# Index loads on a signal of their own, a wait for stores moved to GpSimd, and gathers spread in time, in a two-layer graph network

### What is the reference?

```python
edge_index = jnp.stack([src, dst])               # row = src, col = dst
h = jnp.maximum(_layernorm(x), 0.0)
# layer 0
deg = jnp.bincount(row, length=n)
deg_inv_sqrt = jnp.where(deg > 0, rsqrt(deg), 0.0)
msg = (deg_inv_sqrt[row] * deg_inv_sqrt[col])[:, None] * h[col]
x = x + relu(segment_sum(msg, row, n) @ W.T + b)
# layer 1
h = jnp.maximum(_layernorm(x), 0.0)
edge = concatenate([h[src], h[dst], edge_feat], axis=-1)
m = relu(relu(edge @ W1 + b1) @ W2 + b2) @ W3 + b3
update = segment_sum(m, dst, n) / jnp.maximum(segment_sum(1, dst, n), 1.0)[:, None]
x = x + h + update
```

### What does the change do?

G's stores are signalled by a semaphore that outlives the first block, and GpSimd waits for it ahead of its gathers in the second block, where SyncE waited at the end of the first. The gathers of a super-block, issued in a row before, are each held until eight more windows have been built (the first twelve) or multiplied. In the edge network the index load has a semaphore of its own, which GpSimd's gathers wait for; it is issued before the wait for the clearing of the feature buffers, the clearing moves from GpSimd to VectorE, and the zeros of the counts are loaded after the first pair's loads.

```diff
+        g_saved = sem("g_saved")
+        G_SAVES = 3 + len(PARTS)
...
                 sp.wait_ge(zeroed, ZEROS * 16)
                 sp.wait_ge(rel_saved, 16)
-                sp.wait_ge(g_saved, 48 + 16 * len(PARTS))
...
+                    GW_STEP = 8
+                    pool.wait_ge(g_saved, 16 * G_SAVES)
                     for k in range(NS):
-                        if k > 1:
-                            pool.wait_ge(unit_made, (k - 1) * SB_WINDOWS)
                         for i in range(ROUND):
                             at = k * ROUND + i
+                            if k == 0:
+                                wait_past(pool, built, i * GW_STEP)
+                            else:
+                                wait_past(pool, unit_made, (k - 1) * SB_WINDOWS + i * GW_STEP)
                             pool.indirect_dma_start(gw[0:ROWS, k % 2, i, :], None, g_tab,
...
-            PAIR_LOADS = 3
+            PAIR_LOADS = 2
...
+                idx_loaded = [sem(f"idx_loaded{j}", ctx) for j in range(PAIRS)]
...
                 def _(sp):
-                    sp.wait_ge(ef_zero, 1)
-                    sp.dma_start(cnt_acc[:, :], zero_b[:, 0:2 * NPP // P].bitcast(F32)).then_inc(cnt_zero, 16)
...
-                        sp.dma_start(idx[j][:, :], src_col[:, bass.ds(q * GROUP, 2 * GROUP)]).then_inc(pair_loaded[j], 16)
+                        sp.dma_start(idx[j][:, :], src_col[:, bass.ds(q * GROUP, 2 * GROUP)]).then_inc(idx_loaded[j], 16)
+                        if isinstance(q, int) and q == 0:
+                            sp.wait_ge(ef_zero, 1)
...
                         node_rows(q + 1, s + 1)
+                        if isinstance(q, int) and q == 0:
+                            sp.dma_start(cnt_acc[:, :], zero_b[:, 0:2 * NPP // P].bitcast(F32)).then_inc(cnt_zero, 16)
...
                 def _(pool):
-                    for j in range(PAIRS):
-                        last = pool.memset(ef[j][:, :], 0.0)
-                    last.then_inc(ef_zero, 1)
-
                     def step(q, s):
-                        pool.wait_ge(pair_loaded[s // 2], slot_count(q, s, 16 * PAIR_LOADS))
+                        pool.wait_ge(idx_loaded[s // 2], slot_count(q, s, 16))
...
+                    for j in range(PAIRS):
+                        last = dve.memset(ef[j][:, :], 0.0)
+                    last.then_inc(ef_zero, 1)
                     for s in range(UNROLL):
                         last = dve.memset(cnt_col[s][:, :], 0.0)
```

More of the change, by code:

```diff
@@ L360, in build_gnn @@
             g_ready = sem("g_ready", ctx)
-            g_saved = sem("g_saved", ctx)
             ids_copied = sem("ids_copied", ctx)
@@ L722, in _ @@
                         pool.memset(w[:, :], 0.0).then_inc(w_zero, 1)
+                    GW_STEP = 8
+                    pool.wait_ge(g_saved, 16 * G_SAVES)
+                    assert ROUND * GW_STEP < SB_WINDOWS and ROUND * GW_STEP < (LAG - 1) * ROUND
                     for k in range(NS):
-                        if k > 1:
-                            pool.wait_ge(unit_made, (k - 1) * SB_WINDOWS)
                         for i in range(ROUND):
                             at = k * ROUND + i
+                            if k == 0:
+                                wait_past(pool, built, i * GW_STEP)
+                            else:
+                                wait_past(pool, unit_made, (k - 1) * SB_WINDOWS + i * GW_STEP)
                             pool.indirect_dma_start(gw[0:ROWS, k % 2, i, :], None, g_tab,
```

### Where does the old version spend its time?

The page is one execution under the profiler, slowest core; times in us unless marked ns, Lnnn a source line. Parts: engine busy times, 40 slices in busy tenths (PEclk is TensorE's granted clock), DMA queues, the critical chain, the costliest instruction groups (busy, mean ns, idle before and its releaser), DMA issues. The chain is left out here.

```text
span 6553.5 us, 150180 instructions
## 1 busy us (share of the span) xinstructions
PE 5434.9 (83%) x42716; PEld 4477.6 (68%) x42717; DVE 3820.2 (58%) x10358; ACT 1726.5 (26%) x2888; POOL 3283.2 (50%) x3418
## 2 busy tenths in 40 slices
PE   3886999999999876878878778888777877787788
PEld 3873888888888764666666666666666666666666
DVE  9999999999999654443444444444444344434433
ACT  1226555555555322111111111111111111111110
POOL 1001000000001124777777777777777777777775
PEclk9999999999999987888888888888888889888887
DMA  6005777777777643333333333333333333333333
GB/s 157 10 0 179 268 269 266 270 269 268 268 270 267 229 123 103 83 85 83 83 85 83 83 85 83 84 84 83 85 84 83 84 85 83 85 83 83 85 83 61
DMA packets 496558, 852.93 MB, mean 130 GB/s; under 512 B 267036, under 2 KB 295934, under 8 KB 496086
## 3 DMA queue, kind: packets, MB, share of 16 engines
q1 hardware_dynamic: 391495, 640.81, 31.0%
q0 software_dynamic: 104960, 210.78, 13.2%
HBM read 579.37 MB, written 271.78 MB: 130 GB/s over the span
## 5 line engine op out<-in xcount | busy, mean ns | idle before, releaser
L1371 POOL DMA_INDIRECT p_got<-p_tab,idx_d x3136 | 2970.8, 947 | 961.3 <-issue 865.5
L1361 DVE TENSOR_TENSOR h<-z,nb 128x512 f32<-128x512 f32 x784 | 542.2, 692 | 1601.0 <-PE z L1337 1595.2
L1357 ACT ACTIVATE h<-z,b_col 128x512 f32<-128x512 f32 x784 | 538.9, 687 | 3412.0 <-PE z L1502 3359.7
L1331 PEld LDWEIGHTS z<-ident_f,p_got 128*128 128x128 f32 x3136 | 416.3, 162 | 1388.2 <-DMA p_got<-p_tab,idx_d 1248.6
L817 PE MATMUL a_ps<-tile_r,pair_l 128*128 128x288 bf16 x6272 | 1209.2, 288 | 84.0 <-DVE tile_r L871 74.2
L871 DVE TENSOR_SCALAR tile_r<-iota_r,key_r,dst_i 128x576 bf16<-128x576 f16 x3136 | 1173.7, 431 | 138.8 <-PE a_ps L817 113.0
L1331 PE MATMUL z<-ident_f,p_got 128*128 128x128 f32 x3136 | 600.1, 323 | 788.2 <-DMA p_got<-p_tab,idx_d 787.9
L838 PE MATMUL out_ps<-gw,a_got 121*128 121x144 bf16 x13716 | 1237.2, 225 | 9.8 <-DVE big L885 6.6
L797 ACT CAST stage<-a_ps 128x576 uint16<-128x576 f32 x1568 | 1001.0, 639 | 730.2 <-PE a_ps L817 707.0
L838 PEld LDWEIGHTS out_ps<-gw,a_got 121*128 121x128 fp8e4 x13716 | 1000.4, 97 | 128.6 <-issue 23.9
L1337 PEld LDWEIGHTS z<-w_sb,h 128*128 128x128 f32 x6272 | 1042.4, 235 | 57.9
(11 more groups left out here) (172 smaller groups left out, 2939.0 us busy)
## 6 DMA issues: line engine op xcount, KB each, us to landing
a_got<-a_tab SPq DMA_DIRECT2D x396, 576.0 KB
a_tab<-stage SPq DMA_DIRECT2D x392, 576.0 KB, 3.1
rel<-rel_row SPq DMA_DIRECT2D x392, 192.0 KB
p_got<-p_tab,idx_d POOLq DMA_INDIRECT x3136
ef<-in_edge_t SPq DMA_DIRECT2D x392, 64.0 KB
q_win<-q_tab SPq DMA_DIRECT2D x784, 24.0 KB
a_tab<-big SPq DMA_DIRECT2D x22, 567.0 KB
q_tab<-q_out SPq DMA_DIRECT2D x14, 672.0 KB, 4.7
```

Of the source, the lines that this page charges most:

```text
L1331: pe.matmul(out_tile, p_rows[:, j, :], ident_f[:, :], start=False, stop=False, is_transpose=True, skip_group_check=True)
L1357: return act.activation(h1[:, :], z1[:, :], ACT.Relu, bias=b1_col[:, 0:1])
L1361: return dve.tensor_tensor(h2[:, :, :], z2[:, :, :], nb2[:, :].unsqueeze(1).to_broadcast([P, GROUP, H]), ALU.max)
L1371: pool.indirect_dma_start(p_rows[:, j, :], None, p_tab, bass.IndirectOffsetOnAxis(idx[:, j:j + 1], 0)).then_inc(landed, 16)
```

### How long did it take before?

| what | value |
|---|---|
| time, median of 3 runs | 6550.95 us (6549.51 to 6552.35) |
| the profiled execution's own time; its span | 6555.28 us; 6553.5 us |
| busy: TensorE, VectorE, ScalarE, GpSimd | 83%, 58%, 26%, 50% of the span |
| 540 to 655 us (windows are built): VectorE | 115.00 of 115 us |
| 655 to 1000 us (windows are built and multiplied): TensorE | 343.44 of 345 us |
| 798 to 815 us (a super-block's twelve gathers run): TensorE | 16.90 of 17 us |
| 781 to 798 us (no gather runs): TensorE | 16.95 of 17 us |
| 2600 to 6430 us (edge network): TensorE, GpSimd | 3071.66, 2897.81 of 3830 us |
| gathers of P: count, busy, mean of one | 3136, 2970.8 us, 947 ns |

### What was predicted before the run?

VectorE was taken to bound window building and GpSimd the edge network. Savings of 6.3 + 5.3 + 0.5, about 12 us or 0.18%, gave a likeliest time of 6538.5 us, range 6531 to 6546.

### Did it help?

Run time stayed within half a per cent, down by 0.43%.

The changed kernel took 6522.41 us (median of 4 runs, 6520.58 to 6525.71) beside 6551.65 us before (6549.51 to 6554.92): a ratio of 0.9957, 95% interval 0.9945 to 0.9968. It is faster by 29 us; the forecast was 12.5, and its range ended at 6531.

The account below looks back on a forecast made before the run.

Parts of the forecast that it names:

- two borders: Starts of the window-building stage and of the edge network, claimed to carry the change: 6.3 us and 5.3 us saved.
- the spreading of the gathers: Window-building stage: spreading G's gathers brings 0 to 1 us, counted as 0.5, as TensorE was busy 16.90 of 17 us.
- the rest of the time should stay: Whole kernel outside the two borders: no change in time was expected there.
- The first border: From G's stores into window building: engines start about 0.5 us behind the last store's issue, near 511 us; 6.3 us saved.
- the slow case: One-hot table's early saves queue behind G's stores, TensorE's clock drops in the edge network: 6565 us; slower by over 0.2%: 0.05.
- GpSimd's own wait for the stores: Window-building stage: this wait costs nothing, as node rows are not needed before 653 us.
- The second border: Into the edge network: index load issued near 2552.1 us, needing 4.2 us to the first gather; 5.3 us saved, perhaps 6.
- GpSimd's gathers pace this stage: Edge network: GpSimd sets the pace, TensorE never holding it up over 0.3 us, so an earlier first gather moves the stage.
- The way to the other side: Strongest way to a slower kernel: early one-hot saves queue, TensorE's lower clock delays edge-network gathers; 6565 us, slower by over 0.2%: 0.05.

### Why was the prediction wrong?

**The main cause.** More than half of the gain, 15.9 us of 29.6 in the traces, came from where GpSimd's prefix sum runs: 25 us of small operations on one partition that add up the counts of extra work of the 784 groups. It stands behind the last gather of G's rows in GpSimd's program and is in no line of the diff. In the kernel before it ran from 2136.6 to 2161.6 us, while VectorE built the one-hot factors of the last windows. Factor operations were held until GpSimd's operation was over, their mean rose from about 425 to 1044 ns, VectorE was busy without a gap, and TensorE got 94 and 69 matmuls done in stretches that otherwise hold 158. With the gathers spread, the last one comes some 84 us later in this stage, the prefix sum starts behind VectorE's last factor, and there is nothing left to delay. Delaying the prefix sum alone, in the kernel before, made it 15.4 us faster (6533.64 beside 6549.08 us); putting it back early in the changed kernel, with the gathers still spread, left 15 us of the 29 (6534.09 us).

A part of the 15.9 us was paid at TensorE's lower clock. It fell only with these stalls: with the prefix sum behind the builds it stayed at 1.00. From 2163.0 to 2166.0 us the prefix sum was over, the granted clock was 0.57 and then 0.50, and TensorE did 24 matmuls; at a clock of 1.00, with 158 in 13.30 us, some 36 would be the estimate. How much of the loss under the prefix sum is the clock's is not separated.

**The step that failed.** The forecast added up the gains at two borders, into the building of windows and into the edge network, and 0.5 us for the spreading of the gathers, 0 to 1 us, since TensorE had been busy 16.90 of 17 us while twelve of them ran in a row; "the rest of the time should stay". The reading of the gathers holds: from the moment when ten of the twelve super-blocks of windows are multiplied to the last built window it took 100.7 us with the gathers in a row and only the prefix sum delayed, and 100.7 with the gathers spread; in the stretch of 1467 us before that, the spreading changed 0.4 us. What failed is that the rest would stay: a wait put ahead of instructions also delays all that follows them on that engine, and what followed the last gather was put at nothing without a reason. The stretch that the forecast read, 798 to 815 us, held gathers only. The trace of the kernel before shows the cost from 2134 to 2160 us, with VectorE busy 13.30 of 13.30 us at half of its instructions.

**The first border: the mechanism right, the size 1.3 us too large.** The forecast was 6.3 us from no longer waiting for G's stores to land (its own figures, 517.48 less 510.45 and 0.5, give 6.5; and its sum of 12.1 gives 6538.9 us and not 6538.5). The next stage did start 0.53 us behind the last issue, as assumed, and 6.5 us came of it (517.48 - 498.57 = 18.9 us from the first store to the start, then 511.86 - 499.45 = 12.4). But 5.0 us were left at the first multiplication: by the trace, SyncE's weight loads and the first save of the one-hot table came late behind G's stores, and ScalarE waited 2.60 us. The forecast had named that queueing, but only as part of the slow case. GpSimd's own wait for the stores, 6.17 us, held up nobody. With SyncE's wait put back the stretch took 154.6 us again.

**The second border: the mechanism right, the size 1.6 us too small.** The forecast was 5.3 us, perhaps 6, from gathers of the edge network that wait for their indices alone. The term that was too small is the way from the index load to the gather: 4.2 us had been taken from a gather that also waited for the feature load, and by itself it took 2.62 us. So the first gather came 6.9 us earlier; the 1.98 us that the ninth gather waited for the second pair's indices took some of that back. With the edge network's part alone undone the kernel took 6526.09 us, about 6 more by the distance to the kernel before. That GpSimd's gathers pace this stage, so that their start moves its end, is in keeping with 3992.0 us from the first gather to the end before and 3991.5 after; that these agree to 0.5 us is in part luck, as the six traces differ by up to 9 us there.

**The way to the other side.** The forecast's slow case wanted early saves that queue and a lower TensorE clock in the edge network. The queueing came and cost about 1.5 us; the granted clock from 2600 to 6430 us was 0.88 before and 0.87 after.

### What carries over to other kernels?

A wait that moves work of one engine moves all the work behind it in that engine's program: look at what follows, and at what the other engines do both where it ran and where it will run. An engine with much idle time is not free to use: here GpSimd's small operations held VectorE's, which shows not as a wait but as more busy time with fewer instructions, so compare the duration of the same operation between stretches, one by one and not by the mean alone. A load whose signal is shared with later loads hides its own latency; take the distance to its user from a case where it came alone.

### What did the runs show of the hardware?

While GpSimd ran a chain of tensor operations on a single partition (additions of mostly 1.5 to 1.9 us, with copies of mostly 0.2 to 0.4 us between), VectorE's tensor-scalar operations on 128x576 elements took 1044 ns in the mean instead of 425; the same 1044 ns came back when the chain was moved to another place. Each one was either held until an operation of GpSimd was over (up to 1.94 us) or took 0.42 to 0.53 us. Of five tensor-tensor operations with both inputs in SBUF one was held so, for 2.06 us, and four took 0.41 to 0.45. Tensor-tensor operations with one input in PSUM were not held: 592 ns beside the chain moved early and 600 beside the chain held late, against 596 without it. GpSimd paid as well: its chain took 25.0 us beside the builds and 24.0 after them, its ten additions 1582 and 1520 ns in the mean. While GpSimd issued twelve indirect gathers instead (798 to 815 us), VectorE's tensor-scalar operations took 431 ns against 424 from 781 to 798 us. The Trainium skill, in "SBUF — State Buffer", section "SBUF: two separate sides", says that VectorE and GpSimd share a pair of SBUF ports as "an exclusive lock, not a bandwidth split", which a VectorE operation in a two-port mode, or one with two SBUF inputs against a GpSimd operation that reads SBUF, runs into. The held operations, and those with one input in PSUM that were not held, agree with it; but no run here shows in which mode the tensor-scalar operations ran, nor tells the port from another cause on the same two engines.

In the same stretch TensorE's granted clock was 0.75 in the mean (2147.0 to 2160.4 us): 0.50, the level of 1.2 GHz, from 2151.0 to 2155.5 us, after TensorE had stood idle from 2146.5 to 2148.0, and 1.00, 2.4 GHz, again from 2157.0. Where the prefix sum ran behind the builds it was 1.00 throughout.
